# Batch 0: the product of gate and up is kept in the PSUM bank of the up values

**Trace summary.** The page is one execution under the profiler, slowest core; times in us unless marked ns, Lnnn a source line. Parts: engine busy times, 40 slices in busy tenths (PEclk is TensorE's granted clock), DMA queues, the critical chain, the costliest instruction groups (busy, mean ns, idle before and its releaser), DMA issues.

```text
span 1624.7 us, 19150 instructions
## 1 busy us (share of the span) xinstructions
PE 1514.8 (93%) x6440; PEld 1146.8 (71%) x6440; DVE 1164.5 (72%) x1635; ACT 658.2 (41%) x1035; POOL 733.2 (45%) x536
## 2 busy tenths in 40 slices
PE   5678699988888999999999999999999999999999
PEld 3333487666666677778777777787777777888787
DVE  6899865899989867588988855788898653333333
ACT  7555344544454433444444344434444321111111
POOL 3589410698888801068768401287787000000000
PEclk9799899999989999999999999999999999999999
DMA  7798547598888774789779645898887458768883
GB/s 262 264 331 316 190 148 240 194 315 302 286 290 278 260 260 154 248 276 292 239 243 286 226 168 174 253 315 272 279 253 240 176 194 247 226 207 251 255 240 99
DMA packets 144945, 395.99 MB, mean 244 GB/s; under 512 B 25456, under 2 KB 66672, under 8 KB 129616
## 3 DMA queue, kind: packets, MB, share of 16 engines
q1 hardware_dynamic: 124624, 342.07, 62.9%
q10 hardware_dynamic: 20224, 52.70, 11.5%
HBM read 306.30 MB, written 68.16 MB: 230 GB/s over the span
## 4 chain that ended last, share of the span: by engine, by line
PE 58%; DVE 19%; issue 7%; ACT 7%; POOL 5%; DMA 2%; ACTq 1%; SPq 0%; DVEq 0%; POOLq 0%
PE b_g L815 14%; PE b_u L815 13%; PE b_u L909 7%; DVE ring L1615 6%; PE b_q L909 3%; PE b_g L909 3%; DVE ring L1621 3%; PE b_q L863 3%; PE b_g L881 3%; DVE tt L1589 2%; POOL ring L1514 2%; PE b_u L848 2%; PE b_g L848 2%; POOL yx L1523 2%; POOL gm L1459 1%
## 5 line engine op out<-in xcount | busy, mean ns | idle before, releaser
L1514 POOL TENSOR_TENSOR ring<-du,rep 128x512 f32<-128x512 f32 x256 | 346.0, 1359 | 111.5 <-DVE du L1694 81.5
L815 PE MATMUL b_g<-xnb,gm 128*128 128x512 f32 (+1 forms) x1440 | 353.8, 395 | 1.1 <-DVE xnb L1592 1.1
L815 PE MATMUL b_u<-xnb,gm 128*128 128x512 f32 (+1 forms) x1440 | 350.0, 392 | 1.0 <-DVE xx L1589 0.9
L1615 DVE TENSOR_TENSOR_SCAN ring<-b_a,ring 128x512 f32<-128x512 f32 x256 | 310.7, 1214 | 15.0 <-ACT b_a L1056 14.4
L1523 POOL TENSOR_TENSOR yx<-yx,ring 128x512 f32<-128x512 f32 x192 | 260.9, 1359 | 121.8 <-DVE ring L1621 121.3
L815 PEld LDWEIGHTS b_g<-xnb,gm 128*128 128x128 f32 (+1 forms) x1440 | 256.6, 180 | 78.9 <-issue 8.6
L815 PEld LDWEIGHTS b_u<-xnb,gm 128*128 128x128 f32 (+1 forms) x1440 | 256.8, 179 | 74.3 <-DVE xx L1589 3.0
L1056 ACT ACTIVATE b_a<-delta,cs 128x512 f32<-128x512 f32 x256 | 173.5, 681 | 112.1 <-DVE ring L1615 111.9
L1589 DVE SCALAR_TENSOR_TENSOR tt<-tt,b_g 128x512 f32<-128x512 f32 (+1 forms) x120 | 81.9, 683 | 169.3 <-ACT tt L1056 168.7
L909 PE MATMUL b_u<-dwt,hhl 128*128 128x512 f32 (+1 forms) x720 | 191.7, 395 | 0.9 <-issue 0.5
L1056 ACT ACTIVATE tt<-b_g 128x512 f32<-128x512 f32 (+1 forms) x120 | 71.1, 593 | 248.1 <-PE b_u L848 206.1
(11 more groups left out here) (248 smaller groups left out, 1926.3 us busy)
## 6 DMA issues: line engine op xcount, KB each, us to landing
gm<-scr_gm SPq DMA_DIRECT2D x64, 1024.0 KB, 9.1
dwt<-scr_dw SPq DMA_DIRECT2D x32, 1536.0 KB, 6.7
rep<-bc_d ACTq DMA_DIRECT2D x64, 512.0 KB, 7.1
gm<-scr_gm SPq DMA_DIRECT2D x32, 768.0 KB, 5.2
scr_gm<-gm SPq DMA_DIRECT2D x20, 1024.0 KB, 7.6
dqt<-scr_dq SPq DMA_DIRECT2D x25, 640.0 KB, 8.7
qat<-scr_qa SPq DMA_DIRECT2D x25, 512.0 KB, 9.3
awt<-aw_h ACTq DMA_DIRECT2D x48, 256.0 KB, 4.7
```

The costliest lines, as they stand in the source:

```text
L815: i = mm(out_b[0:IW[m], :], w, v, start=(n == 0), stop=(n == 11 and not is_routed(s)))
L1514: v.tensor_tensor(ring_at(nb, T), du[:, T % 4, :], rep[:, N % NREP, 0], ALU.mult).then_inc(pool_dbu, 1)
L1615: v.tensor_tensor_scan(w, ba[T % 2][:], w, 0.0, ALU.mult, ALU.add).then_inc(dve_scan, 1)
```

**Timings so far.**

| what | value |
| --- | --- |
| time, median of 3 | 1624.6 us |
| the profiled execution | 1626.78 us, span 1624.7 us |
| PE busy | 1514.8 us (93%) |
| DVE busy | 1164.5 us (72%) |
| ACT busy | 658.2 us (41%) |
| POOL busy | 733.2 us (45%) |
| 210 to 260 us (shared stages of batch 0) | PE 50.00, DVE 34.49, POOL 5.10 us busy |
| 310 to 360 us (routed stages of batch 0) | PE 45.72, DVE 46.32, ACT 23.57, POOL 45.10 us busy |
| 410 to 460 us (routed stages of batch 0) | PE 44.46, DVE 46.02, ACT 26.41, POOL 41.78 us busy |

**Computes.**

```python
def _fused_linear(x, W, qa, qb, scale, w):
    out = x @ W.T
    a = jnp.einsum('th,krh->tkr', x, qa)
    b = jnp.einsum('tkr,khr->tkh', a, qb)
    mix = jnp.einsum('tkh,tk->th', b, w)
    return out + scale[None, :] * mix

def expert(muW, gW, gqa, gqb, gs, uW, uqa, uqb, us, dW, dqa, dqb, ds, w):
    xe = x + w @ muW.T
    gate = jax.nn.silu(_fused_linear(xe, gW, gqa, gqb, gs, w))
    up = _fused_linear(xe, uW, uqa, uqb, us, w)
    return _fused_linear(gate * up, dW, dqa, dqb, ds, w)
```

**Patch.** For stages of batch 0, the product h is written over the up values in their PSUM bank; the rounding and the subtraction read it there. TensorE's wait before tile 2, which takes the bank of tile 0, is for the low half of tile 0 in these stages.

```diff
+
+        def in_place(s):
+            return s < NX
 
         def first_tile(e):
...
                 elif m == 1:
                     need(pe, dve_dn, LC * (s - 1) + 3)
+                elif in_place(s):
+                    pe.wait_ge(dve_hl, IC * s + 1)
                 else:
                     pe.wait_ge(dve_h, IC * s + 1)
...
                 need(act, pe_dn, LC * s)
                 act.wait_ge(dve_h, IC * s + m + 1)
-                rounded(hh[0:w, m], tt[0:w, m % 2, :]).then_inc(act_hh, 1)
+                rounded(hh[0:w, m], bu[m][0:w, :] if in_place(s) else tt[0:w, m % 2, :]).then_inc(act_hh, 1)
...
                 dve.wait_ge(dve_g2, IC * s + m + 1)
-                stt(t, t, 0.5, bu[m][0:w, :], ALU.mult, ALU.mult).then_inc(dve_h, 1)
+                h = bu[m][0:w, :] if in_place(s) else t
+                stt(h, t, 0.5, bu[m][0:w, :], ALU.mult, ALU.mult).then_inc(dve_h, 1)
                 if mid:
                     steps(s // NX + 1, mid)
                 dve.wait_ge(act_hh, IC * s + m + 1)
-                lo(hl[0:w, m], t, hh[0:w, m]).then_inc(dve_hl, 1)
+                lo(hl[0:w, m], h, hh[0:w, m]).then_inc(dve_hl, 1)
```

**Effect.** The edit hardly moved the run time (-0.28%).

The kernel after takes 1622.21 us (median of 17 runs, 1617.97 to 1625.79) against 1626.75 us before in the same comparison (17 runs, 1622.92 to 1631.48). The ratio is 0.9972 with a 95% interval of 0.9962 to 0.9981: 4.5 us less, between 3.1 and 6.2. The profiled execution took 1620.03 us, its span is 1617.9 us.

A forecast was written before the change was run, and what follows sets the result against it. VectorE was taken to set the pace in batch 0's routed stages, with TensorE waiting for it. As stated, 1624.6 - 4.9 - 1 + 1 (not on the path) + 0.5 = 1620.6 us, range 1616.0 to 1624.8.

The forecast's parts named there:

- 4.9 and 1 saved: Subtraction in batch 0's routed stages falls to about 680 ns: VectorE saves 4.9 us (310-560 us), perhaps 1 in the first.
- 1 not on the path: Of VectorE's saving in batch 0's routed stages, 1 us is lost, turning into VectorE idle time in front of ScalarE.
- 0.5 of new wait: Third tile's matmuls wait for the first tile's low half: 0.2 to 0.5 us in some routed stages, 0.5 in all.
- The product and the rounding cost what they did: In the changed stages of batch 0, the product written to PSUM and the rounding should cost what they do now.
- GpSimd may gain a little: Beside VectorE in batch 0's routed stages, GpSimd may gain a little as well; no size given.
- The other side: Third tile 1 us later in seven routed stages, unabsorbed, subtraction gains little: about 1629 us; slower by over 0.2%: chance 0.08.

**Why the prediction was right, and where it was off.**

The forecast was 1620.6 us from a base of 1624.6, so 4.0 us less; measured were 4.5 (3.1 to 6.2). The terms that were forecast, 4.9 and 1 saved, 1 not on the path and 0.5 of new wait, add up to 1620.2 us and not 1620.6, so they stand for 4.4 us less. The base was the median of 3 runs and came out 2.1 us low (1626.75 in 17 runs); what is judged is the difference. The main cause of the outcome is that the subtraction for the low half no longer reads two SBUF tiles while GpSimd works. In the routed stages of batch 0 it took 681 to 1767 ns before and takes 677 to 692 after. Before, each of the 13 subtractions from 310 to 560 us that began during an operation of GpSimd ended 0.54 to 0.61 us after that operation; after, this tie is gone. With this one operand moved to PSUM, beside the new wait, and product and rounding left in SBUF, the kernel took 1623.24 us against 1627.15 (ratio 0.9969, 0.9958 to 0.9980), as much as the whole change gives, within the intervals. In that run the bank held the up values and not the product, so the low half was another number, from the same instruction.

- *The subtraction comes down from 972 and 924 ns to about 680, 4.9 us in 310 to 560 us, and 1 us more in the first routed stage.* Right: 688 and 682 ns, 4.85 us. In the first routed stage the three subtractions took 3.33 us before, and three at 0.69 are 2.07, so 1.3 us. The prediction named the condition, two SBUF inputs while GpSimd works; that the subtraction stands until GpSimd's operation ends is what the traces add.
- *The product and the rounding cost what they did.* Right for the time: the product went from 687 to 696 ns. The rounding went from 624 to 590 ns, which was not forecast, and no worth of it shows here: with the new wait and the rounding alone from PSUM the kernel took 1626.99 us against 1627.15 (ratio 0.9989 to 1.0008). ScalarE is busy 122 of 250 us in these stages and stands idle before the rounding.
- *Most of the saving lies on the path; 1 us is lost to idle time.* Right within the uncertainty. 4.85 + 1.3 = 6.1 us were saved on VectorE and 4.5 arrived in the medians, so 1.6 were lost, and by the interval anything from none to 3. In the one pair of profiles 5.8 us arrived from the start of batch 0 to its eighth routed stage, but there TensorE's clock was higher after the change. VectorE is busy 228 of 250 us there, and TensorE waits for its last results in these stages, so a shorter instruction moves the whole stage.
- *The new wait for the bank costs 0.2 to 0.5 us in some stages, 0.5 us in all.* In a stage it is somewhat more, and in the whole change it isn't there. With the wait alone TensorE stood 1.5 us in three stages, longest 0.7, and the kernel took 1626.95 us against 1627.15 (ratio 0.9999, 0.9990 to 1.0008, so a cost of 0.5 us is neither shown nor ruled out). In the whole change, from 310 to 560 us, TensorE does not stand for the low half before the third tile at all, because the low half itself comes earlier: I had set the end of the long subtraction (363.40 us) against the matmuls, and not that of the short one. In the same stage after the change it begins at 361.55 us and takes 0.69, and the matmuls of the third tile begin at 362.39, 0.15 us behind its end, with 0.37 us of idle time in front of their weight loads against 0.36 before the change. This is the term that was mis-sized.
- *GpSimd may gain a little.* It does: its additions into `y` went from 1382 to 1323 ns and its products from 1402 to 1379. That this adds to the gain is possible, but was not measured by itself.
- *The other side: VectorE falls behind, the third tile starts 1 us later in seven stages and the subtraction gains little, which gives about 1629 us.* It needed a subtraction that gains little; it gained 0.24 to 0.28 us each time on average.

That the terms add up to within 0.1 us of the measured 4.5 is in part luck: the interval is 3 us wide, the wait was counted too high, and the first stage's saving and the loss on the way too low.

The Trainium skill, "SBUF — State Buffer", section "Who interferes with whom", states that a VectorE instruction with two SBUF inputs contends with a GpSimd instruction that reads SBUF, and that the one that comes second waits until the first has finished. The traces agree: two SBUF inputs take 693 ns where GpSimd is idle and up to 1767 where it works, and one SBUF input beside a PSUM one stays within 677 to 692 ns. The Trainium skill, "VectorE: DVE Perf Modes", section "The TRN2 errata", gives a PSUM source of VectorE a fixed cost of 120 cycles against 58 for an SBUF source; an estimate from that page, at its 0.96 GHz, makes the subtraction about 65 ns longer from PSUM, if one PSUM input beside an SBUF one counts as such a source. The trace doesn't show it for this instruction: 688 ns from PSUM, 693 from SBUF with GpSimd idle.

One thing besides could have passed for a cause. TensorE's mean granted clock from 310 to 560 us was 0.94 of full speed in the profile of before and 0.97 in that of after. Over the timed runs it was nearly equal, on average over the whole kernel: 0.9769 in the 32 runs of before that the other kernels were compared with, and 0.9777 in the 17 of after. Within the runs of each of the six kernels (93 in all) the time was on average 0.55 us shorter for each 0.001 more of clock, so by estimate this difference accounts for 0.4 of the 4.5 us. In the two profiled executions the clock over the whole kernel was 0.976 and 0.981, which by the same estimate is 2.7 us, enough for the 2.3 us by which they are further apart than the medians. Whether the change itself raises the clock was not tested.

**What to carry to other kernels.**

Look at the spread of an instruction's duration before its mean: a group at 681 to 1767 ns is not a slow instruction but one that is held up, and the engine that works at the same moment tells by what; if the ends of the long ones lie at a fixed distance behind the ends of the other engine's operations, as here (0.54 to 0.61 us), that is the engine. Where VectorE sets the pace beside a busy GpSimd, an instruction with two SBUF inputs can be worth giving one from PSUM (4.5 of 1626.75 us here), if the value was made beside a PSUM bank anyway and the bank's next user arrives later than the last reader. When a change both shortens an operation and adds a wait on its end, price the wait with the new duration.

**What was not expected of the hardware.**

ScalarE's rounding of 128x512 values into SBUF took 624 ns from SBUF and 589 or 590 ns from PSUM, in every one of the six kernels, from 310 to 560 us. VectorE's product in place, with the same bank as input and output, took 696 ns against 688 with its output in SBUF, both in the kernel that moved only the second and third tile: writing over its own input in PSUM, and not into SBUF, cost 8 ns.
